# Tile 14's fourth direct column fetched line by line, part of it from ScalarE between units

**Profiler page.** One profiled execution on the slowest core, in us unless ns is written; L12 is line 12 of the kernel. 1 busy time (PEld: TensorE's weight loads), 2 busy tenths in 40 slices (PEclk: granted clock), 3 DMA queues, 4 the chain that ended last, 5 costly groups with the idle time before them and its releaser, 6 DMA issues.

```text
span 143.4 us, 2582 instructions
## 1 busy us (share of the span) xinstructions
PE 83.1 (58%) x454; PEld 57.0 (40%) x454; DVE 113.3 (79%) x422; ACT 35.1 (24%) x76; POOL 102.3 (71%) x120
## 2 busy tenths in 40 slices
PE   0020000002303200899998499899997999979992
PEld 0000000002202200577775366666755676656541
DVE  3799999999999999999995687679794978356340
ACT  3300300000000000323333024434444334423541
POOL 5777777777777777777777777777777777777700
PEclk9999999999999999999999969999999999999999
DMA  3143211111111111111111111111111111111100
GB/s 85 9 68 62 41 15 19 17 15 15 10 15 15 19 19 15 17 13 12 15 17 17 17 15 14 17 12 17 14 15 15 21 14 12 17 19 14 14 9 2
DMA packets 8113, 2.82 MB, mean 20 GB/s; under 512 B 6247, under 2 KB 8071, under 8 KB 8093
## 3 DMA queue, kind: packets, MB, share of 16 engines
q0 software_dynamic: 3392, 1.80, 11.6%
q10 hardware_dynamic: 2928, 0.44, 1.7%
q1 hardware_dynamic: 1773, 0.38, 1.4%
HBM read 2.60 MB, written 0.01 MB: 18 GB/s over the span
## 4 chain that ended last, share of the span: by engine, by line
POOL 62%; issue 21%; PE 8%; DMA 3%; ACT 2%; DVE 1%; POOLq 0%; DVEq 0%
POOL direct L434 36%; POOL pool L434 26%; PE sums L987 2%; DMA direct<-in_rows,direct_row 2%; PE xt L944 2%; DMA idx_first<-in_r_idx 1%; PE sums L971 1%; PE end_bank L1009 1%; PE xt L932 1%; PE end_bank L1001 1%; ACT h L1098 1%; ACT ends L1104 1%; ACT x L1093 0%; PE tables L1015 0%; POOLq L452 0%
## 5 line engine op out<-in xcount | busy, mean ns | idle before, releaser
L434 POOL DMA_INDIRECT direct<-in_rows,direct_row x60 | 57.0, 949 | 19.0 <-issue 18.0
L434 POOL DMA_INDIRECT pool<-in_rows,pool_row x45 | 42.5, 943 | 13.7 <-issue 13.7
L944 PE MATMUL xt<-to_sample,pool 128*114 128x256 f32 x106 | 29.4, 402 | 2.6 <-DVE pool L826 2.6
L987 PE MATMUL sums<-x,w_win 114*82 114x256 f32 x106 | 28.7, 389 | 0.1
L1093 ACT COPY x<-xt 114x512 f32<-114x512 f32 (+3 forms) x37 | 19.1, 520 | 39.0 <-PE xt L944 27.6
L805 DVE TENSOR_SCALAR to_sample<-tables,sample 128x256 f32<-128x256 f32 x53 | 25.1, 474 | 0.0
L944 PEld LDWEIGHTS xt<-to_sample,pool 128*114 128x114 f32 x106 | 18.3, 185 | 10.2 <-issue 6.3
L987 PEld LDWEIGHTS sums<-x,w_win 114*82 114x82 f32 x106 | 16.0, 155 | 6.3 <-ACT x L1093 0.6
L820 DVE TENSOR_TENSOR pool<-tables,pool 128x192 f32<-128x192 f32 (+1 forms) x27 | 9.4, 350 | 5.6 <-issue 2.8
L659 DVE TENSOR_TENSOR to_slot<-slot_i,tables 128x3072 bf16<-128x3072 uint32 x4 | 13.4, 3345 | 0.0
L857 DVE TENSOR_SCALAR fm_line<-sums,fm_scale,fm_shift 18x256 f32<-18x256 f32 (+1 forms) x9 | 4.6, 511 | 11.0 <-PE sums L957 4.2
(11 more groups left out here) (150 smaller groups left out, 114.4 us busy)
## 6 DMA issues: line engine op xcount, KB each, us to landing
direct<-in_rows SPq DMA_DIRECT2D x288, 0.1 KB
direct<-in_rows ACTq DMA_DIRECT2D x96, 0.1 KB
direct<-in_rows,direct_row POOLq DMA_INDIRECT x60, 2.5
pool<-in_rows,pool_row POOLq DMA_INDIRECT x45, 2.5
w_win<-in_W ACTq DMA_DIRECT2D x17, 24.0 KB
idx<-in_r_idx SPq DMA_DIRECT2D x1, 208.0 KB, 2.7
w_rows<-in_W SPq DMA_DIRECT2D x1, 88.0 KB
single_at<-single_byte SPq DMA_DIRECT2D x3, 0.5 KB, 3.6
```

Source lines behind the costliest of these rows:

```text
L434: nc.gpsimd.indirect_dma_start(out=rows, out_offset=None, in_=rows_dram, in_offset=bass.IndirectOffsetOnAxis(ap=numbers, axis=0)).then_inc ...
L944: last = nc.tensor.matmul(xt[k % 2][0:X_ROWS, j * SPAN:(j + 1) * SPAN], lhsT=pool[:, v, TURN], rhs=to_sample[:, m % AHEAD, j, :], start=Tr ...
L987: last = nc.tensor.matmul(sums(h, all_rows, HT * h, HT), lhsT=w1_win[:, LOWS.index(low(c, h)), :], rhs=x[k % 2][0:X_ROWS, j * SPAN:(j + 1) ...
```

**Timings so far.**

| What | Value |
|---|---|
| time, median of 3 runs | 145.49 us |
| the profiled execution: its time, its span | 145.13 us, 143.4 us |
| PE (TensorE matmul) busy | 83.1 us, 58% |
| DVE (VectorE) busy | 113.3 us, 79% |
| ACT (ScalarE) busy | 35.1 us, 24% |
| POOL (GpSimd) busy | 102.3 us, 71% |
| GpSimd's direct fetches (L434), 60 of them | 57.0 us busy, 19.0 us idle before them |
| share of the chain that ended last | POOL 62%, issue 21%, PE 8% |
| granted TensorE clock, mean | 0.988 |

**Reference program.**

```python
f_ix = jnp.arange(F)[None, :]
linear_term = fm_bias + lin_w[f_ix, idx].sum(axis=1)
e = fm_emb[f_ix, idx]
s = e.sum(axis=1)
fm_out = linear_term + 0.5 * ((s * s).sum(axis=-1) - (e * e).sum(axis=(1, 2)))
d = dnn_emb[f_ix, idx].reshape(B, F * E)
h = jax.nn.relu(d @ W1 + b1)
h = jax.nn.relu(h @ W2 + b2)
dnn_out = (h @ W3 + b3)[:, 0]
y = jax.nn.sigmoid((jnp.stack([fm_out, dnn_out], axis=1) @ Wf + bf)[:, 0])
```

**Patch.** All four direct columns of tile 14 are now fetched line by line: 512 lines where there were 384. SyncE takes 300 of them in batches of 30 register loads (before: 288 in batches of 32). ScalarE takes 112 before its first unit (before: 96), in batches of 28, and 100 more between units 2 and 29: in cycles of seven units, a load of 25 byte numbers behind the first unit's copy, then 4, 4, 4, 4, 4 and 5 lines behind the copies of the next six. GpSimd has one indirect fetch fewer. The windows of W1 that ScalarE loaded with 17 DMAs come in one DMA with an overlapping access pattern.

```diff
--- before.py
+++ after.py
@@ -92,11 +93,16 @@
 
 
 
+
     SINGLE_TILE = TILES - 2
-    SINGLES = [(SINGLE_TILE, i) for i in range(3)]
+    SINGLES = [(SINGLE_TILE, i) for i in range(DIRECT)]
     assert (1 + F * V) * ROW < 1 << 24
-    BATCH = 32
-    BY_ACT = 32
+    BY_SP, SP_BATCH = 300, 30
+    ACT_FIRST, ACT_BATCH = 112, 28
+    PER_UNIT, UNIT_BATCH = 4, 25
+    BETWEEN = len(SINGLES) * P - BY_SP - ACT_FIRST
+    BATCH_UNITS = 1 + UNIT_BATCH // PER_UNIT
+    assert BY_SP % SP_BATCH == 0 and ACT_FIRST % ACT_BATCH == 0 and BETWEEN % UNIT_BATCH == 0
     PAIR = 2
     PIECES = [(HT * h, HT) for h in range(NH - 1)] + [(TILES - 2, 1), (TILES - 1, 1)]
     PARTS = PIECES
@@ -140,6 +146,9 @@
 
     NEAR = N - 6
     BEYOND = len(PARTS) - 3
+    BETWEEN_FROM = 2
+    BETWEEN_TO = BETWEEN_FROM + BATCH_UNITS * (BETWEEN // UNIT_BATCH)
+    assert BETWEEN_TO <= NEAR
     assert FINAL[BEYOND] == NEAR - 1 and all(k + 3 < NEAR for k in FINAL[:BEYOND])
     assert all(UNITS[k][0] == "visits" for k in range(NEAR, NEAR + 3))
     assert all(FINAL[h] < OPENS[h + 4] for h in range(NH - 4)) and OPENS[LATE] > LEFT_AT + 1
@@ -365,16 +374,23 @@
 
         row_bytes = rows_dram.rearrange("n r -> (n r)").unsqueeze(0).bitcast(U8)
 
-        def fetch_singles(engine, start, stop):
-            numbers = [engine.alloc_register(f"number{b}") for b in range(BATCH)]
-            for j, (t, i) in enumerate(SINGLES):
+        def load_bytes(engine, numbers, first):
+            for j in range(first // P, (first + len(numbers) - 1) // P + 1):
                 engine.wait_ge(single_made[j], 16)
-                for first in range(start, stop, BATCH):
-                    engine.load(numbers, single_at[:, j * P + first:j * P + first + BATCH])
-                    for b in range(BATCH):
-                        byte = bass.RuntimeValue.of_register_unchecked(numbers[b], min_val=0, max_val=4 * F * V * ROW)
-                        engine.dma_start(direct[first + b:first + b + 1, t, i, :].bitcast(U8),
-                                         row_bytes[:, bass.ds(byte, 4 * ROW)]).then_inc(single_landed[j], 16)
+            engine.load(numbers, single_at[:, first:first + len(numbers)])
+
+        def fetch_single(engine, number, r):
+            j, p = divmod(r, P)
+            t, i = SINGLES[j]
+            byte = bass.RuntimeValue.of_register_unchecked(number, min_val=0, max_val=4 * F * V * ROW)
+            engine.dma_start(direct[p:p + 1, t, i, :].bitcast(U8), row_bytes[:, bass.ds(byte, 4 * ROW)]
+                             ).then_inc(single_landed[j], 16)
+
+        def fetch_singles(engine, start, stop, numbers):
+            for first in range(start, stop, len(numbers)):
+                load_bytes(engine, numbers, first)
+                for b, number in enumerate(numbers):
+                    fetch_single(engine, number, first + b)
 
         def await_direct(engine, t, fields):
             singles = [j for j, (tile, i) in enumerate(SINGLES) if tile == t]
@@ -400,7 +416,8 @@
 
             sp.wait_ge(ident_made, 2)
             sp.dma_start(w1_field[E:ROW + 1, D1:WIDE], ident[0:TERMS, 0:TERMS]).then_inc(w1_field_loaded, 16)
-            fetch_singles(sp, 0, P - BY_ACT)
+            numbers = [sp.alloc_register(f"number{b}") for b in range(SP_BATCH)]
+            fetch_singles(sp, 0, BY_SP, numbers)
 
             sp.wait_ge(y_kept, len(PARTS))
             sp.dma_start(out.rearrange("(p t) -> p t", p=P), y[:]).then_inc(stored, 16)
@@ -917,7 +934,7 @@
             pe.wait_ge(got_kept, NG)
             pe.wait_ge(ident_made, 2)
             pe.wait_ge(weights_made, 2)
-            pe.wait_ge(w1_loaded, 16 * (1 + len(LOWS)))
+            pe.wait_ge(w1_loaded, 16 * 2)
             all_rows = slice(0, WIDE)
 
             def turn(k):
@@ -1063,10 +1080,11 @@
             nc.scalar.copy(w1_win[:], zero_row[0:X_ROWS, :].unsqueeze(1).broadcast_to([X_ROWS, len(LOWS), WIDE])
                            ).then_inc(win_zeroed, 1)
             act.wait_ge(win_zeroed, 1)
-            for i, f in enumerate(LOWS):
-                act.dma_start(w1_win[TERMS:X_ROWS, i, 0:D1], W1[f * E:(f + WIN) * E, :]).then_inc(w1_loaded, 16)
+            windows = bass.AP(W1.tensor, W1.offset, [[D1, WIN * E], [E * D1, len(LOWS)], [1, D1]])
+            act.dma_start(w1_win[TERMS:X_ROWS, :, 0:D1], windows).then_inc(w1_loaded, 16)
             nc.scalar.copy(left_wide[:], zero_row[:].unsqueeze(1).broadcast_to([P, TILES, WIDE])).then_inc(left_zeroed, 1)
-            fetch_singles(act, P - BY_ACT, P)
+            numbers = [act.alloc_register(f"number{b}") for b in range(max(ACT_BATCH, UNIT_BATCH))]
+            fetch_singles(act, BY_SP, BY_SP + ACT_FIRST, numbers[:ACT_BATCH])
             act.wait_ge(small_loaded, 16 * 8)
 
             def put(k):
@@ -1112,9 +1130,20 @@
                 nc.scalar.activation(y[:, t:t + n], logit_ps[:, t:t + n], ACT.Sigmoid, bias=const_c[:, 1:2]
                                      ).then_inc(y_kept, 1)
 
+            def fetch_between(k):
+                batch, n = divmod(k - BETWEEN_FROM, BATCH_UNITS)
+                at = BY_SP + ACT_FIRST + batch * UNIT_BATCH
+                if n == 0:
+                    load_bytes(act, numbers[:UNIT_BATCH], at)
+                else:
+                    for b in range(PER_UNIT * (n - 1), UNIT_BATCH if n == BATCH_UNITS - 1 else PER_UNIT * n):
+                        fetch_single(act, numbers[b], at + b)
+
             for k in range(NEAR):
                 put(k)
                 keep(k)
+                if BETWEEN_FROM <= k < BETWEEN_TO:
+                    fetch_between(k)
                 if k - 1 in FINAL:
                     end_first(FINAL.index(k - 1))
                 if k - 2 in FINAL:
```

More of the change, by code:

```diff
@@ L71, in deepfm_kernel @@
     LOWS = sorted({low(c, h) for c, h in VISITS})
+    assert LOWS == list(range(len(LOWS)))
     assert all(GSTEP * (h // 2) <= c < GSTEP * (h // 2) + GCOLS for c, h in VISITS)
```

**Effect.** New time over old: 1.164, so slower.

The changed kernel takes 169.19 us (median of 4 runs, 168.68 to 170.19) against 145.48 us before, a ratio of 1.164 with a 95% interval of 1.161 to 1.168. The profiled execution took 170.19 us with a span of 168.4 us, 25.0 us longer than the span before.

What follows compares the result with a forecast made beforehand. GpSimd's indirect fetches set the landings; the end runs from tile 13's direct fetches through TensorE and ScalarE. The sum was 145.49 + 0.9 (delay) - 0 (removed fetch) = 146.4 us, range 145.2 to 148.0.

Steps and rivals of the forecast that it cites:

- The price of a register load: In ScalarE's queue between units: each load of byte numbers takes 2.2 us, as in the trace before.
- Loads between units: In ScalarE's queue: loads overlap a copy already started; four lines (1.36 us) mostly hidden, 2.2 us load iterations and five lines not.
- The slip of the last direct pieces: Five lines ahead of ScalarE's last direct copy: transpose slips 0.35 us, up to 1.25 us with up to 0.9 us carried over.
- The removed fetch: Late in GpSimd's stream: only tile 15's four fetches move forward, by about 1.25 us; expected gain 0 to 0.2 us.
- The start of ScalarE: Near the start: single packed-weights load frees some 8 us, used up by 16 lines and one load; slack until first transposes.

**Why the prediction was wrong.**

The forecast was slower by 0.9 us, to 146.4 us; measured were 23.7 us. The kernel did get slower, as forecast, but for another reason: the forecast's delay ran through ScalarE's queue between units, and the measured one came from SyncE's queue, which had no term in the sum. So the direction was luck. What failed is one price, carried over to loads that start elsewhere, and one queue taken to cost nothing.

- **The price of a register load.** The prediction took 2.2 us for every load, from the three of ScalarE in the trace of before. All loads there had 32 numbers and began at multiples of 128 bytes. The diff changed the batches to 30 and 25 numbers, so that eight of 18 loads began off a multiple of 16 bytes; those took 6.3 us on SyncE and 5.5 to 5.6 us on ScalarE. This is the main cause of the 23.7 us: with every load moved to a multiple of 16 bytes and batches and lines untouched, the changed kernel took 145.8 and 147.4 us instead of 169.19 us, and with the byte numbers of the kernel before shifted by 8 bytes, that kernel took 182.0 us instead of 146.4 us.
- **SyncE's end.** Its lateness was not named as a danger at all; the prediction spoke of SyncE nowhere. In the kernel before its last line left at 124.6 us. With all loads moved it left at 131.5 us, early enough for tile 14's transpose at 136.8. With five loads of 6.3 us it left at 153.6 us, and tile 14's transpose moved from 134.5 to 155.5 us.
- **Loads between units.** The step was that lines and loads in ScalarE's queue overlap the copy ahead of them and hold up only what stands behind. It held for the lines: four take 1.2 to 1.6 us and start about 0.07 us after the copy ahead of them. It did not cover loads of 5.5 to 5.6 us: with only SyncE's loads moved the span was 156.5 us, 10.8 us above the one with all moved, of which 8.75 us came with ScalarE's three long loads.
- **The slip of the last direct pieces.** Forecast was that the five lines ahead of ScalarE's copy delay the transpose of tiles 12 and 13 by 0.35 us, and that up to 0.9 us more is carried over from earlier units. With all loads moved the first part measured 0.41 us, and the second 2.14 us: the transpose began at 129.06 instead of 126.51 us, 2.55 us later, in an execution of 147.4 us. Part of the carried delay comes from the first load between units, behind which a piece's copy ran at 64.52 instead of 62.27 us; the prediction had not priced that one. How much of the rest is the kernel's and how much the chip's is open: on that chip the kernel before itself took 145.4 to 147.6 us, and whether the change without its long loads is slower than before was not resolved.
- **The removed fetch.** A gain of 0 to 0.2 us was forecast, because the end hangs on tile 13's rows and TensorE's work behind them. The runs agree as far as they resolve: leaving the fetch out of the kernel before gave a ratio of 1.001 (0.995 to 1.007), which excludes a gain of 1.25 us, the whole step of one fetch, but not one of 0.2 us.
- **The start of ScalarE.** Forecast was that the single load of the packed weights frees some 8 us, that 16 more lines and a load use them up, and that slack is left. The slack was there: the first transposed piece was copied at 58.34 instead of 58.26 us. Of the 8.4 us freed only 5.0 reached the lines, which began at 12.67 instead of 17.63 us.
- **The clock.** Not in the forecast: tile 14's late lines left TensorE waiting for 9.7 us, the granted clock fell to 0.50, and the last stretch took 9.7 us instead of 6.6 us. That is 3.0 us of the profiled span's 25.0 us. The kernel before with its byte numbers shifted had the same 9.7 us at 0.50.

**What to carry to other kernels.**

A duration read from a trace holds for the operands it was measured with: when a diff changes the size of a batch, work out where each batch then starts, and whether every price that is carried over was measured at such a place. Numbers that a sequencer loads into registers should start at a multiple of 16 bytes, for instance in batches of a multiple of four 32-bit numbers. And before pricing the engine in which a change inserts work, add up the whole queue of every engine that the diff lengthens, up to the time at which its last result is needed.

**What the runs showed of the hardware.**

- A load of registers from SBUF that started at a multiple of 16 bytes, counted from the start of its tile, took 2.0 to 2.6 us for 30 or 32 numbers and 1.9 to 2.0 us for 25 or 28 on ScalarE. Odd multiples, such as 240, were as short. Starting 8 bytes off it took 6.3 us for 30 numbers and 6.6 to 7.1 us for 32; starting 4, 8 or 12 bytes off it took 5.5 to 5.6 us for 25. Per number this is 6.33 / 30 = 0.21, 5.56 / 25 = 0.22 and 6.73 / 32 = 0.21 us, against 2.12 / 32 = 0.07 us. Why the price differs was not shown.
- The Trainium skill, in Runtime: NRT & Kernel Launch, section "Instruction fetch mechanics", puts a load of registers at about 200 ns for each, in bulk too. The same page, section "The ~15µs preamble/postamble breakdown", describes the loads it speaks of as loads from HBM; those of this kernel read SBUF. The loads off 16 bytes still agree, at 0.21 to 0.22 us; those at multiples of 16 bytes, at 0.07 us a register, do not, and there the measurement decides. By the page's figure each of the twelve loads of the kernel before would have taken an estimated 6.4 us; they took 2.0 to 2.4 us, and 6.6 to 7.1 us when their source was shifted.
